# An RWKV attention layer plus a ternary FFN: own tiles' two products in the same banks, ternary weights at the end of the first phase

## What was changed

In B the order of the FFN tiles becomes other0, own0, other1, own1, after groups 4, 9, 16 and 21. An own tile's FFN product is left open in its banks, and the attention product of the same tile is summed onto it; DVE adds the sum once, so the separate additions of own0 and own1 are gone. For that, the FFN input is scaled by beta instead of 128 / gamma and clipped at +/-(128 - EPS) * gamma * beta / 128, and no product is scaled afterwards. In the last row of A the sum of |W| moves to group 17; the GpSimd reduction, the rounding and the signs move behind the row's last group. PE starts B when the signs are done, as before.

```diff
-FFN_AFTER = {4: "own0", 8: "other0", 16: "own1", 20: "other1"}
+FFN_AFTER = {4: "other0", 9: "own0", 16: "other1", 21: "own1"}
 BANK_USES = {"A": ["attn0", "attn1"],
-             "B": ["own0", "other0", "attn0", "own1", "other1", "attn1"]}
+             "B": ["other0", "attn0", "other1", "attn1"]}
...
 # attn_out
-                        if j == 0:
+                        if j == 0 and ph == "A":
                             pe.wait_ge(dve_out, first_bank + q + 1)
-                        nc.tensor.matmul(OUT[:, q, :], hi, WH["o"][:, j, :], start=(j == 0), stop=False)
+                        nc.tensor.matmul(OUT[:, q, :], hi, WH["o"][:, j, :], start=(j == 0 and ph == "A"),
+                                         stop=False)
...
 # ffn_out
                         last = nc.tensor.matmul(OUT[:, q, :], AL[:, ch, q * P:(q + 1) * P], WQ[:, ch, :],
-                                                start=False, stop=(ch == CH - 1))
+                                                start=False, stop=(not own_tile and ch == CH - 1))
...
 # FFN input in B (ACT, then DVE)
                     nc.scalar.activation(U[:, r, :], ZA[:, ch, :], ACT.Copy,
-                                         scale=sc[:, 4:5]).then_inc(act_u, 1)
+                                         scale=sc[:, 2:3]).then_inc(act_u, 1)
-                    V.tensor_scalar(U[:, r, :], U[:, r, :], QB - FFN_EPS, -QB + FFN_EPS, ALU.min,
+                    V.tensor_scalar(U[:, r, :], U[:, r, :], sc[:, 4:5], sc[:, 3:4], ALU.min,
                                     ALU.max).then_inc(dve_x, 1)
...
 # ACT, last row of A
-                    if last_a and g in TERNARY_AT:
-                        i = TERNARY_AT[g]
-                        act.wait_ge(dve_q, 3)
-                        nc.scalar.activation(WQ[:, i, :], ZB[:, i, :], ACT.Sign, ...
                 rwkv_hi(b, ph, CHUNKS - 1)
+                if last_a:
+                    act.wait_ge(dve_q, 3)
+                    for i in range(CH):
+                        nc.scalar.activation(WQ[:, i, :], ZB[:, i, :], ACT.Sign, ...
...
 # DVE
-                    if what.startswith("attn"):
-                        V.tensor_tensor(tile[:, q, :], tile[:, q, :], OUT[:, q, :], ALU.add).then_inc(dve_out, 1)
-                    else:
-                        V.scalar_tensor_tensor(tile[:, q, :], OUT[:, q, :], sc[:, 7:8], tile[:, q, :],
-                                               ALU.mult, ALU.add).then_inc(dve_out, 1)
+                    V.tensor_tensor(tile[:, q, :], tile[:, q, :], OUT[:, q, :], ALU.add).then_inc(dve_out, 1)
-            ADDS_AT = {5: [("own0", [0])], 6: [("own0", [1])], 7: [("own0", [2, 3])],
-                       9: [("other0", [0])], 10: [("other0", [1])], 11: [("other0", [2])], 12: [("other0", [3])],
-                       17: [("own1", [0])], 18: [("own1", [1])], 19: [("own1", [2, 3])],
-                       21: [("other1", [0, 1])], 22: [("other1", [2, 3])]}
+            ADDS_AT = {5: [("other0", [0])], 6: [("other0", [1])], 7: [("other0", [2, 3])],
+                       17: [("other1", [0])], 18: [("other1", [1])], 19: [("other1", [2, 3])]}
-                    if last_a and g == 6:
+                    if last_a and g == 17:
                         ternary_sum()
-                    if last_a and g == 14:
-                        quantise()
...
                 if last_a:
+                    quantise()
                     scales()
                 add_out(b, ph, "attn1")
...
 # GpSimd, last row of A: moved from between the two normalisations of own1 to behind the row
+            pool.wait_ge(dve_q, 1)
+            G.partition_all_reduce(sc[:, 1:2], sc[:, 0:1], P, bass.bass_isa.ReduceOp.add).then_inc(pool_sum, 1)
```

More of the change, by code:

```diff
@@ L45 @@
 SLOTS = [(kind, ch) for kind in SLOT_KINDS for ch in range(4)]
+SLOT_KINDS_B = ["ffn_other0", "ffn_own0", "mix_own1", "ffn_other1", "ffn_own1", "mix_next0"]
+SLOTS_B = [(kind, ch) for kind in SLOT_KINDS_B for ch in range(4)]
 STATS_ORDER = ["other0", "own1", "other1", "next0"]
-FFN_AFTER = {4: "own0", 8: "other0", 16: "own1", 20: "other1"}
-FFN_TILES = ["own0", "other0", "own1", "other1"]
+FFN_AFTER = {4: "other0", 9: "own0", 16: "other1", 21: "own1"}
+FFN_TILES = ["other0", "own0", "other1", "own1"]
 RING = 4
 BANK_USES = {"A": ["attn0", "attn1"],
-             "B": ["own0", "other0", "attn0", "own1", "other1", "attn1"]}
+             "B": ["other0", "attn0", "other1", "attn1"]}
 ATTN0_AFTER = 12
@@ L225, in slot_of, with first_slot @@
         def slot_of(ph, n):
-            return ("mix_next0", n) if ph == "P" else SLOTS[n]
-        def first_slot(kind):
-            return SLOTS.index((kind, 0))
+            return ("mix_next0", n) if ph == "P" else (SLOTS_B if ph == "B" else SLOTS)[n]
+        def first_slot(kind, ph="A"):
+            return (SLOTS_B if ph == "B" else SLOTS).index((kind, 0))
         def normed_count(b, ph, kind):
@@ L259, in bank_use @@
                 return 2 * Q * b + before
-            return 2 * Q * HALF + 6 * Q * (b - HALF) + before
+            return 2 * Q * HALF + 4 * Q * (b - HALF) + before
         def slot_ahead(g, is_last):
@@ L331, in batch_a @@
                     for ch in range(CH):
-                        sp.dma_start(ZA[:, ch, :], ffn_in[HALF, 0, ch]).then_inc(s_fld[ch], 16)
+                        sp.dma_start(ZA[:, ch, :], ffn_in[0, 0, ch]).then_inc(s_fld[ch], 16)
                 sp.wait_ge(dve_out, BANKS + bank_use(b, "A", "attn1") + Q)
@@ L340, in load_ffn_input @@
                 bb = b - HALF if "other" in what else b
-                if what == "own0":
-                    sp.wait_ge(act_u, slots_before(b - 1, "B", first_slot("ffn_other1") + ch) + 1)
-                else:
-                    last = FFN_TILES[FFN_TILES.index(what) - 1]
-                    sp.wait_ge(act_u, slots_before(b, "B", first_slot(f"ffn_{last}") + ch) + 1)
+                i = FFN_TILES.index(what)
+                before, last = (b, FFN_TILES[i - 1]) if i else (b - 1, FFN_TILES[-1])
+                sp.wait_ge(act_u, slots_before(before, "B", first_slot(f"ffn_{last}", "B") + ch) + 1)
                 sp.dma_start(ZA[:, ch, :], ffn_in[bb, int(what[-1]), ch]).then_inc(s_fld[ch], 16)
@@ L349, in batch_b @@
                 for ch in range(CH):
-                    load_ffn_input(b, "other0", ch)
-                for ch in range(CH):
-                    load_ffn_input(b, "own1", ch)
+                    load_ffn_input(b, "own0", ch)
                 sp.wait_ge(dve_out, BANKS + bank_use(b, "B", "other0") + Q)
                 sp.dma_start(out_t[b - HALF, 0], ZB[:, :, :]).then_inc(s_parkst, 16)
-                load_ffn_input(b, "other1", 0)
+                for ch in range(CH):
+                    load_ffn_input(b, "other1", ch)
                 sp.wait_ge(s_parkst, 32 * (b - HALF) + 16)
@@ L360, in batch_b @@
                 sp.dma_start(out_t[b, 0], X[0][:, :, :]).then_inc(s_xst[0], 16)
-                load_ffn_input(b, "other1", 1)
+                load_ffn_input(b, "own1", 0)
                 sp.wait_ge(s_xst[0], 16 * b + 16)
@@ L364, in batch_b @@
                     sp.dma_start(X[0][:, :, :], x_t[b + 1, 0]).then_inc(s_x[0], 16)
-                load_ffn_input(b, "other1", 2)
-                load_ffn_input(b, "other1", 3)
+                for ch in range(1, CH):
+                    load_ffn_input(b, "own1", ch)
+                sp.wait_ge(dve_out, BANKS + bank_use(b, "B", "other1") + Q)
+                sp.dma_start(out_t[b - HALF, 1], ZB[:, :, :]).then_inc(s_parkst, 16)
                 if not is_last:
                     for ch in range(CH):
-                        load_ffn_input(b + 1, "own0", ch)
-                sp.wait_ge(dve_out, BANKS + bank_use(b, "B", "other1") + Q)
-                sp.dma_start(out_t[b - HALF, 1], ZB[:, :, :]).then_inc(s_parkst, 16)
+                        load_ffn_input(b + 1, "other0", ch)
                 if is_last:
@@ L401, in _ @@
             pe.sem_inc(pe_rw, BANKS - 1)
-            pe.sem_inc(pe_ah, BANKS - 1)
+            pe.sem_inc(pe_ah, CH)
             def transpose_slot(b, ph, n, src):
@@ L479, in ffn_out @@
             def ffn_out(b, what):
-                first_bank = bank_use(b, "B", what)
-                start_slot = first_slot(f"ffn_{what}")
+                own_tile = what.startswith("own")
+                first_bank = bank_use(b, "B", f"attn{what[-1]}" if own_tile else what)
+                start_slot = first_slot(f"ffn_{what}", "B")
                 for ch in range(CH):
@@ L490, in ffn_out @@
                         last = nc.tensor.matmul(OUT[:, q, :], AL[:, ch, q * P:(q + 1) * P], WQ[:, ch, :],
-                                                start=False, stop=(ch == CH - 1))
-                        if ch == CH - 1:
+                                                start=False, stop=(not own_tile and ch == CH - 1))
+                        if ch == CH - 1 and not own_tile:
                             last.then_inc(pe_out, 1)
-                    if ch < CH - 1:
```

(60 more changed lines are left out.)

## The computation

```python
xn = _layernorm(x)
# attention branch
k = exp(minimum(xm @ Wk.T, 60)); v = xm @ Wv.T; r = xm @ Wr.T    # xm mixes xn with its shifted self
rwkv = sigmoid(r) * wkv / sum_k                                   # wkv, sum_k: decaying sums over time
attn = rwkv @ Wo.T
# FFN branch
xn2 = layernorm(xn, eps 1e-3) * ln_gamma + ln_beta
beta = mean(abs(weight))
w_q = clip(round(weight / (beta + EPS)), -1, 1)
gamma = max(abs(xn2))                       # over ALL of the input
xq = clip(xn2 * QB / gamma, -QB + EPS, QB - EPS)          # QB = 128
ffn = (xq @ w_q) * (gamma * beta / QB)
out = x + attn + ffn
```

## Where the time went without the edit

| | |
|---|---|
| time | 950.24 us |
| profiled execution | 949.18 us, span 947.4 us |
| PE busy | 896.8 us (95%) |
| DVE busy | 783.8 us (83%) |
| ACT busy | 516.9 us (55%) |
| POOL busy | 197.8 us (21%) |
| granted PE clock | 0.991 of full speed |

### One profiled run, no edit

One profiled execution on the slowest core, in us unless ns is written; L12 is line 12 of the kernel. 1 busy time (PEld: TensorE's weight loads), 2 busy tenths in 40 slices (PEclk: granted clock), 3 DMA queues, 4 the chain that ended last, 5 costly groups with the idle time before them and its releaser, 6 DMA issues.

```text
span 947.4 us, 13151 instructions
## 1 busy us (share of the span) xinstructions
PE 896.8 (95%) x4096; PEld 725.4 (77%) x4096; DVE 783.8 (83%) x1351; ACT 516.9 (55%) x842; POOL 197.8 (21%) x274
## 2 busy tenths in 40 slices
PE   2799999999999998899999999999999999999998
PEld 2678778787877787687878877778778787787786
DVE  6898989889898979698878887788779787787785
ACT  5374757566674756375564654454646445556442
POOL 6643333151424323320010200202002001020000
PEclk9899999999999999999999999999999999999999
DMA  7332315050414142041504315034052150240502
GB/s 266 107 117 76 147 47 176 12 207 5 169 64 144 66 144 78 17 162 43 200 24 158 108 46 192 30 100 144 25 185 78 55 188 22 89 166 12 178 1 89
DMA packets 50914, 97.96 MB, mean 103 GB/s; under 512 B 3264, under 2 KB 3264, under 8 KB 50880
## 3 DMA queue, kind: packets, MB, share of 16 engines
q1 hardware_dynamic: 50880, 97.54, 30.2%
HBM read 55.58 MB, written 41.94 MB: 103 GB/s over the span
## 4 chain that ended last, share of the span: by engine, by line
DVE 40%; PE 27%; issue 15%; ACT 13%; POOL 3%; DMA 1%; DVEq 1%; ACTq 0%; SPq 0%; POOLq 0%
DVE scans L876 9%; PE kvr L457 5%; PE kvr L455 5%; PE kvr L456 5%; DVE bn_stats L756 4%; DVE rwkv_lo L896 4%; DVE k_and_kv L866 3%; DVE k_and_kv L892 3%; DVE evacuated L795 2%; PE out_banks L470 2%; DVE xm_lo L819 2%; PE out_banks L471 2%; PE out_banks L472 2%; DVE k_and_kv L883 2%; PE out_banks L488 2%
## 5 line engine op out<-in xcount | busy, mean ns | idle before, releaser
L1038 POOL TENSOR_SCALAR stat_work<-mean_var 128x4 f32<-128x4 f32 x24 | 7.8, 324 | 536.7 <-DVE mean_var L761 496.5
L488 PE MATMUL out_banks<-w_ternary,ffn_hi 128*128 128x512 f32 x256 | 100.5, 393 | 9.8 <-DVE ffn_lo L819 9.8
L455 PE MATMUL kvr<-xm_hi,wk_hi 128*128 128x512 f32 x256 | 104.5, 408 | 5.3 <-ACT shifted_part L547 5.3
L455 PE MATMUL kvr<-xm_hi,wr_hi 128*128 128x512 f32 x256 | 105.2, 411 | 0.0
L470 PE MATMUL out_banks<-wo_hi,rwkv_hi 128*128 128x512 f32 x256 | 103.3, 403 | 2.0 <-DVE rwkv_lo L896 1.7
L455 PE MATMUL kvr<-xm_hi,wv_hi 128*128 128x512 f32 x256 | 103.5, 404 | 0.0
L471 PE MATMUL out_banks<-wo_lo,rwkv_hi 128*128 128x512 f32 x256 | 101.9, 398 | 0.0
L472 PE MATMUL out_banks<-wo_hi,rwkv_lo 128*128 128x512 f32 x256 | 101.8, 398 | 0.0
L457 PE MATMUL kvr<-xm_hi,wk_lo 128*128 128x512 f32 x256 | 101.2, 395 | 0.0
L457 PE MATMUL kvr<-xm_hi,wr_lo 128*128 128x512 f32 x256 | 101.1, 395 | 0.0
L456 PE MATMUL kvr<-xm_lo,wk_hi 128*128 128x512 f32 x256 | 100.7, 393 | 0.0
(11 more groups left out here) (108 smaller groups left out, 1948.6 us busy)
## 6 DMA issues: line engine op xcount, KB each, us to landing
ffn_input<-evacuated SPq DMA_DIRECT2D x64, 256.0 KB, 3.2
other<-ffn_input SPq DMA_DIRECT2D x64, 256.0 KB, 2.9
x<-in_x SPq DMA_DIRECT2D x15, 1024.0 KB, 5.7
other<-in_x SPq DMA_DIRECT2D x8, 1024.0 KB, 5.2
attn_scratch<-x SPq DMA_DIRECT2D x8, 1024.0 KB, 4.4
parked<-attn_scratch SPq DMA_DIRECT2D x8, 1024.0 KB, 6.6
out<-parked SPq DMA_DIRECT2D x8, 1024.0 KB, 4.6
out<-x SPq DMA_DIRECT2D x7, 1024.0 KB, 4.9
```

The lines of the kernel that those rows point to most:

```text
L455: nc.tensor.matmul(KVR[:, m, :], hi, XH[t][:, ch, :], start=(ch == 0), stop=False)
L488: nc.tensor.matmul(OUT[:, q, :], AH[:, ch, q * P:(q + 1) * P], WQ[:, ch, :], start=(ch == 0), stop=False)
```

## A guess before measuring

TensorE was taken to set the time where the change acts. The terms -8.5 - 4.7 + 1.7 + 0.5 were summed to -11 us, making 939.2 us, range 935.5 to 945.0.

## On the chip

Change in run time: -1.7%.

The changed kernel takes 933.59 us (median of 4 runs, 932.82 to 934.08), against 949.61 us for the kernel before beside it: a ratio of 0.983 (95% interval 0.981 to 0.984), 16.0 us less. The prediction was 939.2 us with a range down to 935.5. The direction and the places of the gain held, but the gain was larger by nearly half than the 11 us forecast, because two terms were too small and the half clock behind one wait was left out.

What follows compares the result with a forecast made beforehand.

Steps and rivals of the forecast that it cites:

- About 8.5 of the 9.8 us of waits come back: Phase B: own tiles' FFN products one group later regain about 8.5 of 9.8 us TensorE waits for fourth low parts.
- Removing 32 additions is worth nothing directly: Phase B: dropping 32 DVE additions, 23.8 us in all, gains nothing directly, as DVE does not end last.
- The products one group later may crowd the mixed chunks: Phase B, groups 10 to 12: new waits, 2 us per tile, 16 us in all, 953 us; slower had chance 0.04.
- The 4.7 us wait for GpSimd goes: Last row of A: TensorE's 4.73 us wait for GpSimd's normalised tile goes as the reduction moves behind the row, -4.7 us.
- +1.7 us for the new chain at the seam: Where A meets B: ternary weights ready near 449.9 us, while TensorE had started B at 448.18 us, +1.7 us.
- The 0.5 us that ScalarE's late start into B was to cost: Start of B: ScalarE begins some 4 us late, which may cost another 0.5 us.
- the move of the sum of |W|: Last row of A: the sum delays DVE at its new place about as much as at its old one, 0.

## Afterwards

### Why the prediction had the right sign and too small a gain

**The main cause.** In phase B the changed kernel is 10.2 us faster (499.2 to 489.0 us), and in the last row of phase A 4.5 us (125.0 to 120.5 us). In B, the FFN product that used to come right after group 8 or 20 came 0.9 to 1.8 us before the low part of its fourth chunk was there. This was so for seven of the eight such products. One group later they find the low part ready, and since the later product is summed in the same banks as the attention product, no additions stand between the two. Neither half brought the whole gain alone. With the products put back one group in the changed kernel, TensorE waited 10.7 us for the low parts again, B took 501.1 us and the kernel 946.25 us. With the products moved later in the old kernel, with separate banks and additions, B took 494.7 us, 4.5 us less instead of 10.2, and the kernel 944.3 us beside 952.4. With half of the additions of each row's second tile placed later still, behind the last chunk's denominator, TensorE waited 16.3 us for banks and that kernel took 964.64 us.

By stretches, the prediction's terms make 8.0 us less in B and 3.0 us less in the last row of A, where 10.2 and 4.5 us were measured. What follows takes its steps one by one.

**"About 8.5 of the 9.8 us of waits come back" was too low.** This is the largest error. All of them came back, and each had cost more than its idle figure. Matmuls overlap: a matmul of 0.39 us started every 0.227 us. At the longest wait, the starts before and after it were 485.72 and 487.88 us, so 1.9 us were lost where the row says 1.77, and the next start came after 0.34 us, another 0.1 us. Taken so from the starts, the seven waits of 9.8 us cost 11.7 us, and the weight loads' waits for the low part add up to 12.9 us. The sum should have been taken from one of these, 3.2 to 4.4 us above the 8.5.

```profile
485.72 0.39 PE L490 MATMUL out_banks<-w_ternary,ffn_lo 128*128 128x512 f32 x1
487.88 0.50 PE L488 MATMUL out_banks<-w_ternary,ffn_hi 128*128 128x512 f32 x1 [1.77 <-DVE ffn_lo L819]
488.22 0.40 PE L490 MATMUL out_banks<-w_ternary,ffn_lo 128*128 128x512 f32 x1
```

The Trainium skill ("Perfetto Trace Analysis", Identifying the Most-Contended Engine) says that the busy share of matmuls is no good measure of how near a kernel is to its roofline, as pipelined TensorE instructions look smaller in a trace, and names the busy share of the weight loads as one of the better measures. Waits are not busy shares, but here too the weight loads were the nearer measure: their waits in B fell by 10.8 us (17.7 to 6.9) where the stretch gained 10.2 us, the matmuls' waits by 7.5 us (10.9 to 3.4).

**"Removing 32 additions is worth nothing directly" was wrong.** The argument was that DVE doesn't end last in B. It does at one place: before the attention product reads the last chunk of a tile, TensorE waited for the low part of the attention result from DVE (rwkv_lo), 4.5 us in 7 waits of the weight loads, and after the change not at all. With 32 idle operations of the same size put back at the old places, 3.2 us of these waits returned and B took 2.0 us more.

**"The products one group later may crowd the mixed chunks" was not seen as described.** It was named as the way to a slower kernel: projections behind the product wait for fresh input, 2 us per tile, 16 us in all. In B no projection waited for it. The new waits are 5.2 us of the weight loads in 7 waits for ScalarE to empty the transposition's bank, and they stand ahead of the product, where it used to fill the time between two transpositions. The forecast had no term for them, and they did not turn the result.

**"The 4.7 us wait for GpSimd goes" was right, and left out what follows it.** In the kernel before, GpSimd showed nothing for 6.0 us ahead of the partition reduction and for 10.7 us behind it. The sum that the reduction reads was done at 365.5 us, before the first gap began. The normalisation behind it waits for a transposition that was done at 376.96 us (it started at 376.30 and took 0.66 us), so it began 7.3 us late, and TensorE waited 4.73 us for its tile:

```profile
372.88 0.72 POOL L1096 PARTITION_ALL_REDUCE scalars<-scalars  x1 [6.02 <-issue]
384.31 2.79 POOL L1058 TENSOR_SCALAR normed<-x,own_stats 128x512 f32<-128x512 f32 x2 [10.72 <-issue]
```

Then TensorE ran at half clock up to about 391 us. The nine matmuls that started from 387.57 us on, until the next start at 391.31 us, took 3.74 us instead of 2.1 us at the usual 0.233 us in this product, 1.6 us lost. The window from 387.1 us has a granted clock of 0.87 before:

```profile
387.10:400.00 12.90, 12.84 (x51) 10.34 (x52) 7.24 (x16) 3.14 (x5) 2.50 (x9) 0.87 0.05 20
```

and 1.00 after. The program is at another place of the row there, so the other columns and the counts don't compare:

```profile
387.10:400.00 12.90, 12.90 (x64) 10.54 (x62) 10.88 (x20) 4.39 (x7) 7.66 (x12) 1.00 0.37 134
```

The Trainium skill ("TensorE: Matmul & The Clock Gate", What's actually happening) gives TensorE's clock only two values, 1.2 and 2.4 GHz; matmuls of 0.43 and 0.23 us from start to start agree. With the ternary work put back in the middle of the row, both the wait of 4.74 us and the clock of 0.87 returned, and the last row of A and B together were 4.1 us longer.

**"+1.7 us for the new chain at the seam" held.** This is the chain between A and B that the later ternary work adds. After the last low part come three small operations, the rounding of 1.29 us and the four signs, and TensorE waits 1.58 us for them (1.7 us by the starts, 440.43 and 442.40 us):

```profile
438.19 1.29 DVE L848 TENSOR_SCALAR parked<-parked,scalars 128x2048 f32<-128x2048 f32 x1
...
439.51 2.56 ACT L715 ACTIVATE w_ternary<-parked,minus_round 128x512 fp32r<-128x512 f32 x4 [2.53 <-DVE parked L848]
```

The 0.5 us that ScalarE's late start into B was to cost agrees in size with one trace: with the ternary work put back, B took 488.3 us instead of 489.0. And the move of the sum of |W| was put at 0. By the starts the last row of A should have gained 6.5 us (4.9 for the wait, 1.6 for the clock) and lost 1.7 at the seam, which is 4.8; it gained 4.5, which leaves some 0.3 us for it and everything else in the row.

**What stays open.** The two parts make 14.7 us. The rest of the 16.0 us lies at the start of the span, where the same instructions differed by 2.2 us between two traces of the changed kernel; no run shows that the change shortens it.

### What to carry to other kernels

A product that comes just before its last operand is there costs more than its idle figure (here 0.3 us more in each of seven waits, by the starts), and moving it by one unit of other work is worth this only if nothing that it feeds is then crowded. Summing two products in the same banks removes the additions exactly where they would be in the way of the second product. One-off work such as a GpSimd reduction belongs where the engine's next result is not wanted soon: the idle time around it, 6.0 us ahead and a next tile that began 7.3 us late, counts more than its own 0.7 us.

### What the runs showed of the hardware that I had not expected

- The partition reduction of 0.72 us was surrounded by 16.7 us in which GpSimd showed nothing (6.02 ahead, 10.72 behind), and by 5.98 and 10.46 us when it was put back at the same place in the changed kernel. In the last case the tile behind it began 7.1 us after the transposition that it waits for. At the end of the row the gap ahead was 5.74 us. The Trainium skill ("GPSIMD Engine Reference", Instruction dispatch) tells of about 6 us for loading code at the first call of a freshly loaded kernel, without a visible instruction; the gap ahead agrees in size, though no run here shows that it is this. The gap behind holds a wait for a transposition too, and no run here shows what the 7 us after that are.
- Such a gap came a second time. Behind the second reduction (the maximum) GpSimd's first operation in B starts late, in both kernels. After the change, DVE's statistics that it needs were done at 460.83 us, and it started at 468.61 us, 7.8 us later; before the change it was 7.0 us. After the change TensorE waited 1.3 us for the tile behind it, at 473.04 us. In the next row the same operation started 0.2 us after its statistics. No run here shows what the time is spent on:

```profile
460.45 0.38 DVE L757 BATCH_NORM_AGGREGATE mean_var<-bn_stats 128x2 f32<-128x6 f32 x4 [0.16 <-DVE bn_stats L752]
468.61 0.20 POOL L1028 TENSOR_SCALAR stat_work<-mean_var 128x4 f32<-128x4 f32 x1 [43.19 <-issue]
473.04 0.66 PE L409 MATMUL transposed<-ident,normed 128*128 128x128 f32 x4 [1.32 <-POOL normed L1048]
...
523.52 0.44 POOL L1028 TENSOR_SCALAR stat_work<-mean_var 128x4 f32<-128x4 f32 x1 [50.54 <-DVE mean_var L757]
```

- TensorE's clock fell to half after a wait of 4.7 us, and also, with the own products one group earlier, after two waits of 1.81 and 1.84 us, while another wait of 1.81 us (at 674.11 us in the same trace) and the seven of up to 1.8 us in B before were not followed by it. So even a wait under 2 us can cost more than its own length, and the length of the wait alone doesn't tell when.
- The start of the span scatters by more than 3 us between programs with the same instructions up to that point: the transposition before the last row of A started at 321.88 to 325.41 us in eight traces.
